# Weighing four banks of a tile: two scaled by ScalarE into SBUF and added by VectorE

## The edit

Quarters 2 and 3 of each tile are divided: ScalarE copies the bank's four products, each scaled by its node coefficient, into a slot of `staged` (four slots, two tiles' worth), and VectorE adds the slot to `psums`. ScalarE's step stands at the same chunk step as VectorE's weighing, behind everything that this step held. Quarters 0 and 1 stay as they were. It holds in all eight blocks.

```diff
--- before.py
+++ after.py
@@ -201,6 +201,7 @@
         kept = sem("kept")
         pair_done = sem("pair_done")
         bank_weighed = sem("bank_weighed")
+        bank_scaled = sem("bank_scaled")
         psums_halved = sem("psums_halved")
         y_ready = sem("y_ready")
         y_hi_ready = sem("y_hi_ready")
@@ -435,11 +436,28 @@
                     nc.scalar.activation(node_b_new[:, t, :], got[:, :, 0:D], ACT.Copy)
                     nc.scalar.activation(node[:, t, :], got[:, :, D:AUX], ACT.Copy).then_inc(node_ready, 1)
 
+            def scale_bank(b, n):
+
+                j, q = n // QUARTERS, n % QUARTERS
+                if q < 2:
+                    return
+                sc.wait_ge(pair_done, b * BANKS + n + 1)
+                if q == 2:
+
+                    sc.wait_ge(y_ready, b * TILES + max(j, 1))
+                    sc.wait_ge(node_ready, b * 2 + j // 2 + 1)
+                for k in range(QK):
+                    done = nc.scalar.activation(staged[:, j % 2 * 2 + q - 2, k * D:(k + 1) * D],
+                                                pair_acc[q][:, k * D:(k + 1) * D], ACT.Copy,
+                                                scale=node[:, j, q * QK + k:q * QK + k + 1])
+                done.then_inc(bank_scaled, 1)
+
             def node_work(b, at):
                 return plan([(LAG + at["mlp"][n], lambda n=n: mlp_relu(b, n)) for n in range(LAYERS)]
                             + [(LAG + at["merge"] + 1, lambda: root(b + len(BATCHES))),
                                (LAG + at["turn"], lambda: take_turned(b)),
-                               (LAG + at["aux"], lambda: take_aux(b))])
+                               (LAG + at["aux"], lambda: take_aux(b))]
+                            + [(LAG + at["pair"](n), lambda n=n: scale_bank(b, n)) for n in range(BANKS)])
 
             sc.wait_ge(consts, 3)
             nc.scalar.activation(spare[:, 0:1], ln_eps[:], ACT.Sqrt)
@@ -657,6 +675,11 @@
                     ve.wait_ge(y_ready, b * TILES + j + 1)
                     coef = node[:, j, 0:QK].rearrange("p (k o) -> p k o", o=1).to_broadcast([P, QK, D])
                     nc.vector.tensor_tensor(psums[:], products, coef, ALU.mult).then_inc(bank_weighed, 1)
+                elif q >= 2:
+                    ve.wait_ge(bank_scaled, (b * TILES + j) * 2 + q - 1)
+                    nc.vector.tensor_tensor(psums[:].rearrange("p k f -> p (k f)"),
+                                            psums[:].rearrange("p k f -> p (k f)"), staged[:, j % 2 * 2 + q - 2, :],
+                                            ALU.add).then_inc(bank_weighed, 1)
                 else:
                     for k in range(QK):
                         done = nc.vector.scalar_tensor_tensor(psums[:, k, :], products[:, k, :],
```

## The computation

```python
h = relu(layernorm(x))
ax1, ax2 = adj @ h, adj @ x2                      # then (2 + eps) *, and three relu(h @ W.T + b) each
x = x + concat(out1, out2) @ Wm.T + bm
h = relu(layernorm(x))
node = h @ W1                                     # 4096 x 16
hw = einsum('nc,kcf->nkf', h, W2)                 # 16 products of 128 columns a node
y = einsum('nk,nkf->nf', node, hw)                # the weighing
x = x + relu(adj @ y + node @ b)
```

## The kernel as it stood

| What | Value |
|---|---|
| time, median of 3 | 718.25 us |
| the profiled execution's own time | 718.17 us |
| its span | 716.4 us |
| TensorE (PE) busy | 684.0 us, 95% |
| VectorE (DVE) busy | 577.0 us, 81% |
| ScalarE (ACT) busy | 378.7 us, 53% |
| PE busy, 110 to 470 us | 360.0 of 360.0 us, granted clock 1.00 |
| PE busy, 550 to 570 us | 15.47 of 20 us, granted clock 0.91 |
| PE granted clock, 564 to 568 us | 0.64 |
| one scaling, L662 (VectorE, 128x128, 384 times) | 344 ns mean, 108.0 us in all |
| four of them in a row, in the chain of waits | 1.13 us |
| PE waiting for L568 (VectorE) | 13.8 us in 9 waits |
| idle gaps of PE before 43.42, 60.15 and 564.91 us | 3.40, 4.02 and 2.67 us |

### One profiled run, no edit

One profiled execution on the slowest core, in us unless ns is written; L12 is line 12 of the kernel. 1 busy time (PEld: TensorE's weight loads), 2 busy tenths in 40 slices (PEclk: granted clock), 3 DMA queues, 4 the chain that ended last, 5 costly groups with the idle time before them and its releaser, 6 DMA issues.

```text
span 716.4 us, 10473 instructions
## 1 busy us (share of the span) xinstructions
PE 684.0 (95%) x3090; PEld 563.3 (79%) x3090; DVE 577.0 (81%) x1076; ACT 378.7 (53%) x485; POOL 46.6 (6%) x57
## 2 busy tenths in 40 slices
PE   3987999999999999999999999999999799999997
PEld 2765888888888888888888888888777578888885
DVE  6899568866966986795798679679999889999996
ACT  4655642553364264336426424652953377777773
POOL 3357000000000000000000000000000000000000
PEclk9999999999999999999999999999999999999999
DMA  9929553445245344435524442683797699999961
GB/s 297 350 93 327 174 176 126 137 146 176 99 165 180 113 132 154 154 117 174 177 88 146 163 156 94 203 291 123 245 362 250 238 376 397 409 390 380 379 237 30
DMA packets 53508, 150.81 MB, mean 211 GB/s; under 512 B 5088, under 2 KB 17408, under 8 KB 53360
## 3 DMA queue, kind: packets, MB, share of 16 engines
q1 hardware_dynamic: 51984, 145.77, 58.4%
q0 software_dynamic: 1504, 4.81, 1.8%
HBM read 144.27 MB, written 6.29 MB: 210 GB/s over the span
## 4 chain that ended last, share of the span: by engine, by line
PE 81%; DVE 12%; issue 3%; ACT 2%; DMA 1%; DVEq 0%; SPq 0%; ACTq 0%
PE bank L806 24%; PE bank L807 24%; PE bank L808 24%; DVE psums L662 4%; DVE adj_lo L568 3%; PE bank L862 2%; DVE normed L615 2%; PE bank L851 1%; PE bank L849 1%; PE bank L848 1%; PE bank L876 1%; DMA adj_raw<-adj_t 1%; ACT adj_hi L389 1%; DVE psums L659 1%; ACT normed L460 1%
## 5 line engine op out<-in xcount | busy, mean ns | idle before, releaser
L568 DVE TENSOR_TENSOR adj_lo<-adj_raw,adj_hi 128x1024 fp32r<-128x1024 f32 x208 | 255.9, 1247 | 47.4 <-ACT adj_hi L389 41.3
L389 ACT ACTIVATE adj_hi<-adj_raw 128x1024 fp32r<-128x1024 f32 x160 | 168.8, 1060 | 180.6 <-PE bank L808 174.4
L806 PE MATMUL bank<-adj_hi,h_hi 128*128 128x512 f32 x512 | 203.7, 398 | 5.7 <-DVE adj_lo L568 5.7
L807 PE MATMUL bank<-adj_lo,h_hi 128*128 128x512 f32 x512 | 200.2, 391 | 0.0
L808 PE MATMUL bank<-adj_hi,h_lo 128*128 128x512 f32 x512 | 200.0, 391 | 0.0
L806 PE MATMUL bank<-adj_hi,x_hi 128*128 128x512 f32 x256 | 102.3, 400 | 19.7 <-POOL x_lo L342 11.7
L806 PEld LDWEIGHTS bank<-adj_hi,h_hi 128*128 128x128 f32 x512 | 96.9, 189 | 27.4 <-DVE adj_lo L568 4.4
L662 DVE SCALAR_TENSOR_TENSOR psums<-bank,node,psums 128x128 f32<-128x128 f32 x384 | 108.0, 344 | 9.8 <-PE bank L808 1.2
L808 PEld LDWEIGHTS bank<-adj_hi,h_lo 128*128 128x128 f32 x512 | 96.6, 189 | 20.6
L807 PEld LDWEIGHTS bank<-adj_lo,h_hi 128*128 128x128 f32 x512 | 96.8, 189 | 18.9
L807 PE MATMUL bank<-adj_lo,x_hi 128*128 128x512 f32 x256 | 101.3, 396 | 0.0
(11 more groups left out here) (90 smaller groups left out, 538.0 us busy)
## 6 DMA issues: line engine op xcount, KB each, us to landing
adj_raw<-adj_t SPq DMA_DIRECT2D x208, 512.0 KB, 4.2
more_raw<-adj_t SPq DMA_DIRECT2D x48, 512.0 KB, 6.1
y<-x SPq DMA_DIRECT2D x8, 256.0 KB, 8.3
staged<-x SPq DMA_DIRECT2D x8, 256.0 KB, 9.3
x_kept<-x_new POOLq DMA_DIRECT2D x8, 256.0 KB, 2.8
node_b_kept<-node_b_new POOLq DMA_DIRECT2D x8, 256.0 KB, 3.1
x<-x_kept SPq DMA_DIRECT2D x8, 256.0 KB, 3.9
node_b<-node_b_kept SPq DMA_DIRECT2D x8, 256.0 KB, 4.4
```

The costliest lines, as they stand in the source:

```text
L389: nc.scalar.activation(adj_hi[:, c % RING, :], adj_raw[:, c % RAW_RING, :], ACT.Copy).then_inc(hi_ready, 1)
L568: nc.vector.tensor_tensor(adj_lo[:, c % RING, :], adj_raw[:, c % RAW_RING, :] if raw is None else raw, adj_hi[:, c % RING, :].bitcast(F32) ...
L806: nc.tensor.matmul(acc, hi, right_hi, start=start, stop=False)
L807: nc.tensor.matmul(acc, hi, right_lo, start=False, stop=False)
```

## On the chip

Slower: a run takes 2.5% more time than it did.

The changed kernel took 736.73 us (median of four runs, 733.91 to 738.0) against 718.48 us for the kernel before in the same comparison. The ratio is 1.0251, 95% interval 1.0218 to 1.0284: slower by 18 us. Its four runs spread over 4 us, and the shortest, 733.91 us, has the highest mean granted clock (0.992 against 0.985 to 0.987). The profiled execution has a span of 734.4 us, 18.0 us more than before.

A forecast was written before the change was run, and what follows sets the result against it. TensorE was taken to bound the first pass, VectorE only about 536 to 564 us. Terms: 718 + 21 (gaps) + 11 (slow clock) - 4.5 (last block) = 745.5, or 735 without slow clock; forecast 744 us, range 732 to 752.

The forecast's parts named there:

- The term for the slow clock: Behind the gaps at block boundaries: some eight matmuls at 0.40 to 0.43 us instead of 0.23, 11 us in all.
- the term for the gap: At seven block boundaries: TensorE idle 3 us before chunk 0, as ScalarE scales bank 15 before emptying acc_h, 21 us.
- The term for the last block: Last block: VectorE's relief saves 3.5 us, the idle gap and slow matmuls behind it may shrink by another 1 us.
- VectorE's relief buys nothing in the seven blocks before.: First seven blocks: TensorE bounds the kernel there, so taking scalings off VectorE gains no time.
- 3 us idle, seven times, 21 us.: Block boundaries: TensorE gets chunk 0 at about 135.1 us instead of 132.04, seven times, 21 us.
- Every boundary's gap brings the slow clock, 11 us.: Behind each boundary gap: slow matmuls cost 1.6 us more, 11 us in all, held likelier than not.
- The last block gains 4.5 us.: Last block: 0.45 us a bank, 0.9 us a tile, 3.5 us, plus perhaps 1 us behind it; 4.5 us subtracted.
- The other side, 714 us.: Block boundaries: bank 15 scaled soon enough for TensorE not to notice, only the last block's relief remains; chance of faster 0.04.

## Afterwards

### Why the prediction was right, and the two terms that it sized too large

The forecast was 744 us, range 732 to 752; measured were 736.73 us. The direction and the wait that makes the loss were forecast rightly. The term for the slow clock was more than twice too large, and the term for the gap too large by a tenth. The term for the last block was near its total, but its parts were not.

**The main cause.** ScalarE runs in order, and scaling a block's last bank (bank 15) was put ahead of copying acc_h (the sum of the products adj @ h) out of its PSUM bank. Bank 15 is TensorE's last work before chunk 0 of the next block, and chunk 0 waits for that copy. In the trace ScalarE is idle for 1.18 us with acc_h complete, scales for 1.01 us, copies for 1.28 us, and TensorE stands 2.39 to 2.43 us at each of seven boundaries between blocks. With the scaling of bank 15 moved behind the copy, and no work added or taken away, the kernel took 716.8 us instead of 736.7, at the same ScalarE work. With bank 15 in the first seven blocks given back to VectorE it took 715.7 us. The kernel before took 718.0 us beside these two. The Trainium skill, "TensorE: Matmul & The Clock Gate", section "Architectural detail: the array is 16× 32×32, not 1× 128×128", says that ScalarE and VectorE take their instructions strictly first in, first out; the trace agrees, with the copy starting at 132.85 us on an accumulator that was complete at 129.76.

**"VectorE's relief buys nothing in the seven blocks before."** Right but for about 1 us. With seven divided banks left in each of these blocks, and bank 15 back on VectorE, the merges of the blocks (one step a block) were 62.1 us apart, no closer than the 61.75 us before. Only the interval into the last block was shorter, 57.93 us against 58.68. There VectorE already held TensorE a little in the kernel before: a gap of 0.39 us before 508.53 us is gone.

**"3 us idle, seven times, 21 us."** The mechanism was right, the size off: four scalings were priced at 1.2 to 1.55 us by four ScalarE instructions on SBUF (1.55 us, normalising x in the kernel before) and took 1.01 us until the next instruction started. The two copies took the 1.28 us forecast. A boundary delayed TensorE by 2.7 us where 3 were forecast, 18.8 us in all.

**"Every boundary's gap brings the slow clock, 11 us."** This step was wrong. The forecast had the granted clock fall behind every gap, from 2.4 to 1.2 GHz, for some eight matmuls. It carried a rule from three gaps of 2.67, 3.40 and 4.02 us to shorter ones. At 2.4 us three of seven were followed by the low level in the profiled execution, 4.8 us in all. With two more scalings ahead, at 2.90 us, six of seven were, and the kernel took 745.4 us, close to what was forecast for the change. The cost of one slow restart, 1.6 us, was right (66.08 against 64.44 us a block). The Trainium skill, "TensorE: Matmul & The Clock Gate", section "HAM oscillation — how this bites in real kernels", describes a kernel in which the wait before each group of matmuls, about 3 to 5 us, makes the group start at the low clock, every time. Here the waits at the boundaries were shorter, 2.39 to 2.95 us, and it was 9 of 14 over the two kernels' profiled executions.

**"The last block gains 4.5 us."** The total was near, by luck in part. The stretch from the last merge to the end fell by 4.2 us. The weighing itself was forecast to gain 3.5 us and gained 2.6. VectorE's addition of 512 columns took 0.69 us, as priced, and a tile became 0.81 us shorter (0.9 forecast), but the first of the four only 0.2, as VectorE waited for ScalarE in it. The shorter gap behind it and its slow matmuls were to give another 1 us. They gave 1.6, because the clock did not fall behind a gap of 1.86 us that had been 2.67 us. That was not sure: in two of five kernels with this gap it fell, and there the stretch was only 2.5 us shorter than before. With the last block alone divided the kernel took 714.0 us against 718.0.

**The other side, 714 us.** That time needs more than bank 15 scaled unnoticed. With bank 15 out of the way the kernel still lost some 2.5 us at the seven boundaries, as scaling bank 14 and a chunk's conversion behind it let ScalarE reach acc_h 0.77 us late. Only the kernel with no divided bank in the first seven blocks took 714.0 us.

### What to carry to other kernels

Before work is handed to an engine with idle time, look at what stands behind it in that engine's order, and at what the new work waits for. ScalarE was 53% busy, yet its copy of acc_h had 0.57 us of slack (ended 131.47, needed at 132.04 us), and the new instruction's wait was on the very last thing before it was needed. Divide work only in the stretch where the relieved engine sets the pace: here the last block, 2.6 us and at times a slow restart less; in the other seven it had 1 us to give at most.

### What the hardware showed beyond that

The clock's fall is not decided by the length of a gap alone, but a longer gap brought it more often. Seven gaps of 2.39 to 2.43 us, ahead of the same work, were followed by the low clock three times, and seven of 2.90 to 2.95 us six times. Over the profiled executions of all six kernels, the gaps of 1.84 to 1.86 us in the last block were followed by it in two of five, the two gaps in each kernel's opening (2.85 to 4.02 us) in all twelve, and gaps of 1.07 to 1.45 us in none of eighteen. One fall costs 1.6 us here. A forecast should therefore give such a term by its chance, not all or nothing. What decides it at equal gaps was not tried.
